# Gate and up behind the third LayerNorm made batch by batch, with four chunks ahead of the shares' spread

## What was changed

The gates of chunks 0 to 2 and the up of chunk 0 are made per batch, in passes of 112 columns: batch 0 behind its own half of LN3, batch 1 behind the other. The logits' passes move between them. EARLY goes from 3 to 4. Eight filler matmuls become three, and the three behind the second turn are gone. The scratch of LN3 and the banks of the spread are others; the fifth spread shares bank 7 with the second and waits for its copy. VectorE's low parts of the weights of ffn slots 0 and 1 are no longer made in one go ahead of the first `hidden`, but inside the loop.

```diff
-EARLY = 3
+EARLY = 4
+HALVED = 3
@@ ln_spare
-        return banks[((0, 1), (0, 1), (3, 4))[m // NB][m % NB]][0:T, 480 + n:481 + n]
+        return banks[m % NB][0:T, 480 + n:481 + n]
@@ spread
-                banks[(5, 6, 7, 0, 1)[i]][:, 0:n * T]...
+                banks[(6, 7, 0, 1, 7)[i]][:, 0:n * T]...
@@ tensor
-            keep_busy(1, banks[2])
+            keep_busy(1, banks[5])
             turn_norm(2 * NB)
-            keep_busy(8, banks[2])
+            keep_busy(3, banks[5])
+
+            def half_high(c, b):
+                unit = ("gate", c)
+                wait_split(pe, unit)
+                pe.wait_ge(ln_hi, 2 * NB + b + 1)
+                for k in range(KD):
+                    matmul_high(pe, gu_bank(c)[:, tok(b)], *weight(unit, k), xt_hi[:, k, tok(b)], k == 0)
+
+            def half_low(c, b):
+                pe.wait_ge(ln_lo, 2 * NB + b + 1)
+                for k in range(KD):
+                    pe.matmul(gu_bank(c)[:, tok(b)], weight(("gate", c), k)[0], xt_lo[:, k, tok(b)], start=False, stop=k == KD - 1)
+
+            def half_up(b):
+                unit = ("up", 0)
+                wait_split(pe, unit)
+                for k in range(KD):
+                    ins = matmul_split(pe, gu_bank(0)[:, TOK + b * T:TOK + (b + 1) * T], *weight(unit, k), xt_hi[:, k, tok(b)], xt_lo[:, k, tok(b)],
+                                       k == 0, k == KD - 1)
+                return ins
...
+            for c in range(HALVED):
+                half_high(c, 0)
+            for c in range(HALVED):
+                half_low(c, 0)
+            turn_norm(2 * NB + 1)
             logits_of(0)
-            turn_norm(2 * NB + 1)
-            keep_busy(3, banks[3])
-            fresh_high(("gate", 0), gu_bank(0)[:, 0:TOK], 2 * NB)
+            half_up(0)
+            half_high(0, 1)
+            half_high(1, 1)
             logits_of(1)
-            fresh_low(("gate", 0), gu_bank(0)[:, 0:TOK], 2 * NB)
+            half_high(2, 1)
+            half_low(0, 1)
+            turn_logits()
+            half_low(1, 1)
+            half_low(2, 1)
+            half_up(1).then_inc(gu_done, 1)
 
             def gate_up(c):
...
+                if c == HALVED:
+                    pe.wait_ge(r_split, 3)
                 for o, kind in ((0, "gate"), (TOK, "up")):
-                    if c == 0 and kind == "gate":
+                    if c < HALVED and kind == "gate":
                         continue
-                    if c == 0 and kind == "up":
-                        turn_logits()
...
-            for c in range(EARLY):
+            for c in range(1, EARLY):
                 gate_up(c)
 
             pe.wait_ge(comb_done, 2)
             for i in range(NSPREAD):
+                if i == NSPREAD - 1:
+                    pe.wait_ge(scale_dve, 1)
@@ vector
-            for c in range(EARLY - 1):
-                split(("ffn", c))
             wait_shares(dve)
...
             for c in range(FCH + LAG):
                 if c < FCH:
                     hidden(c)
-                if c >= EARLY - 1:
-                    split(("ffn", c))
+                split(("ffn", c))
                 if 1 <= c <= FCH:
                     hidden_lo(c - 1)
```

More of the change, by code:

```diff
@@ L476, in spread @@
         return (scale[:, 2 * i:2 * i + 2].rearrange("p e b t -> p (e b) t")[:, 0:n],
-                banks[(5, 6, 7, 0, 1)[i]][:, 0:n * T].rearrange("p (n t) -> p n t", t=T))
+                banks[(6, 7, 0, 1, 7)[i]][:, 0:n * T].rearrange("p (n t) -> p n t", t=T))
     def wait_shares(eng):
```

## The computation

```python
x = x + _L0_xattn_ref(_layernorm(x, axis=-1), ctx, mask, ...)
x = x + _L0_ffn_ref(_layernorm(x, axis=-1), ...)      # LN3 is this _layernorm

# _L0_ffn_ref, x: (2 sequences, 112, 512) on a core
logits = jnp.einsum('bsh,eh->bse', x, gate_w)          # 8 experts
probs = softmax(logits); top_w, top_i = top_k(probs, 2)
combine = one_hot(top_i) * (top_w / sum(top_w))        # share of each expert
h = silu(x @ w_gate[e]) * (x @ w_up[e])                # 8 experts x 352 columns
moe_out = sum over e of combine[e] * (h @ w_down[e])
shared = (silu(x @ sw_gate) * (x @ sw_up)) @ sw_down   # 1408 columns
return moe_out + shared * sigmoid(x @ shared_gate_w)
```

## The kernel as it stood

| | before |
|---|---|
| median of the runs | 396.4 us (396.34 to 417.19) |
| profiled execution, its own time | 398.92 us |
| its span, slowest core (6) | 397.1 us |
| spans of the cores | 393.8 to 397.1 us |
| granted clock, die 0 / die 1 | 0.994 / 0.986 |
| PE busy | 388.2 us (98%) |
| DVE busy | 273.5 us (69%) |
| ACT busy | 234.8 us (59%) |
| POOL busy | 120.1 us (30%) |

### Profiler output for the unedited kernel

How to read it: one execution, slowest core, us unless ns; L and a number is a source line. 1 busy time by engine, 2 the same in 40 slices (tenths; PEclk the granted TensorE clock), 3 DMA queues, 4 the chain that set the end, 5 groups by cost and what they waited for, 6 DMA issues and landing times.

```text
span 397.1 us, 7814 instructions; the slowest of 8 cores (393.8 to 397.1 us)
## 1 busy us (share of the span) xinstructions
PE 388.2 (98%) x2764; PEld 341.8 (86%) x2764; DVE 273.5 (69%) x670; ACT 234.8 (59%) x558; POOL 120.1 (30%) x132
## 2 busy tenths in 40 slices
PE   8999999899999999999999999999999999999996
PEld 8899999655556999889999998799999999999994
DVE  2999998697875655554464467659977777776752
ACT  2897877554644764865666676466555464555540
POOL 3570002166624264874656676110000000000000
PEclk9988999999999899999999999999999999999999
DMA  6975672021316524232222224025655654756201
GB/s 189 309 252 175 193 264 82 0 83 29 132 10 229 160 81 158 56 106 79 84 81 82 85 85 150 1 82 164 231 198 204 191 205 162 237 170 217 94 0 46
DMA packets 11941, 53.19 MB, mean 134 GB/s; under 512 B 2016, under 2 KB 2896, under 8 KB 11904
## 3 DMA queue, kind: packets, MB, share of 16 engines
q1 hardware_dynamic: 11488, 52.47, 40.7%
q10 hardware_dynamic: 416, 0.23, 0.2%
HBM read 52.24 MB, written 0.46 MB: 133 GB/s over the span
## 4 chain that ended last, share of the span: by engine, by line
PE 92%; ACT 2%; DVE 2%; DMA 2%; issue 1%; SPq 0%; POOL 0%; ACTq 0%; DVEq 0%
PE bank L191 25%; PE bank L192 24%; PE bank L193 24%; PE bank L720 7%; PE bank L809 3%; PE bank L668 2%; DMA w_raw<-in_w_dram 2%; PE bank L694 1%; PE bank L742 1%; PE bank L706 1%; ACT w_hi L954 1%; PE bank L680 1%; PE bank L564 1%; PE bank L936 0%; DVE x L1571 0%
## 5 line engine op out<-in xcount | busy, mean ns | idle before, releaser
L191 PE MATMUL bank<-xt,w_hi 128*128 128x224 f32 x464 | 129.5, 279 | 1.0 <-DVE q_lo L1597 1.0
L192 PE MATMUL bank<-xt,w_hi 128*128 128x224 f32 x464 | 128.6, 277 | 0.0
L193 PE MATMUL bank<-xt,w_lo 128*128 128x224 f32 x464 | 128.1, 276 | 0.0
L954 ACT ACTIVATE w_hi<-w_raw 128x512 fp32r<-128x512 f32 x175 | 100.6, 622 | 3.2 <-DMA w_raw<-in_w_dram 3.1
L191 PEld LDWEIGHTS bank<-xt,w_hi 128*128 128x128 f32 x464 | 89.9, 194 | 4.6 <-issue 2.2
L192 PEld LDWEIGHTS bank<-xt,w_hi 128*128 128x128 f32 x464 | 90.0, 194 | 1.7 <-issue 0.2
L193 PEld LDWEIGHTS bank<-xt,w_lo 128*128 128x128 f32 x464 | 90.1, 194 | 0.0
L1226 POOL TENSOR_TENSOR w_lo<-w_raw,w_hi 128x512 fp32r<-128x512 f32 x53 | 68.2, 1306 | 55.6 <-ACT w_hi L954 55.6
L1350 DVE TENSOR_TENSOR w_lo<-w_raw,w_hi 128x512 fp32r<-128x512 f32 x123 | 80.1, 704 | 2.3 <-ACT w_hi L954 2.2
L1195 ACT ACTIVATE silu<-bank 128x224 f32<-128x224 f32 x33 | 11.8, 356 | 52.9 <-PE bank L193 52.9
L1732 DVE TENSOR_TENSOR scaled<-silu,scale 128x224 f32<-128x224 f32 (+3 forms) x41 | 15.9, 389 | 27.6 <-ACT silu L1195 27.5
(11 more groups left out here) (203 smaller groups left out, 765.0 us busy)
## 6 DMA issues: line engine op xcount, KB each, us to landing
w_raw<-in_w_dram SPq DMA_DIRECT2D x63, 768.0 KB, 4.6
w_raw<-in_w_dram SPq DMA_DIRECT2D x3, 256.0 KB, 7.8
c_raw<-in_ctx_t_dram SPq DMA_DIRECT2D x2, 376.0 KB, 6.8
x<-in_x_dram SPq DMA_DIRECT2D x2, 224.0 KB, 3.8
out_dram<-x SPq DMA_DIRECT2D x2, 224.0 KB, 2.4
b_out<-in_b_out_dram SPq DMA_DIRECT2D x1, 224.0 KB, 11.5
par<-in_par_dram ACTq DMA_DIRECT2D x1, 148.0 KB, 3.5
mask_raw<-in_mask_dram SPq DMA_DIRECT2D x1, 82.0 KB, 11.9
```

What stands on the lines that cost most here:

```text
L191: pe.matmul(out, w_hi, x_hi, start=start, stop=False)
L192: pe.matmul(out, w_hi, x_lo, start=False, stop=False)
L193: return pe.matmul(out, w_lo, x_hi, start=False, stop=stop)
L954: act.activation(hi(unit), raw(unit), ACT.Copy).then_inc(hi_done["act"], 1)
```

## Measured

The edit cost 1.7% of the run time.

The changed kernel takes 404.63 us (median of all runs, 403.3 at best) and is slower: the ratio to before is 1.0172, 95% interval 1.0111 to 1.0232. On the 396.4 us of before that is 6.8 us, and by the interval anything from 4.4 to 9.2 us. (A part of the runs of either kernel fell into a slower state that has nothing to do with the change; the ratio leaves them out, the medians do not.) The prediction was 397.4 us, with a range of 395.2 to 399.4.

A forecast was written before the change was run, and what follows sets the result against it. Behind the third LayerNorm TensorE's order of work was taken as the bound. The spread 1.1 us later, less 0.1 us, moves the first down by +1.0 us on 396.4 us: 397.4 us predicted, range 395.2 to 399.4.

The forecast's parts named there:

- What bounds the stretch: TensorE's order of work: Behind the third LayerNorm: TensorE's order of work bounds the kernel, with PE busy 98% of the span.
- A 112-column pass costs between half of a 224-column pass (0.057 us) and a spread transpose (0.092 us), estimated 0.070 us: Ahead of the spread: 96 such passes take 6.7 us, so the spread begins 1.1 us later than before.
- TensorE alone gains 1.6 us: Up to the first down: spread 1.1 us later, but one more chunk, 2.7 us, made ahead; gain 1.6 us.
- The strongest way to the other side: At the first down: VectorE's chain is shorter, TensorE hardly waits, the 1.6 us gain stays; 394.8 us, no chance of its own.
- The chunk made ahead is lost at the first down pass: Spread to first down: h_lo again comes about 7.0 us behind the spread, TensorE idles some 2.3 us.
- The passes behind stay as they were: Behind the changed stretch of about 21 us: the passes stay as they were.
- +1.0 us forecast: At the first down: it moves with the spread, +1.1 - 0.1 = +1.0 us.

## Review

### Why the prediction was wrong

**The main cause of the outcome** is that a matmul pass of 112 columns costs the same 0.111 us as one of 224, when each pass loads its own 128 columns of weights (the trace has one weight load for each matmul, 2796 of both). The change turned 48 passes of 224 columns into 96 of 112, so it added 5.3 us of TensorE's time (48 x 0.111) and got 2.7 us back from fillers and waits that it did away with. The stretch from the third LayerNorm's first turn (its first transpose on TensorE) to the spread (the 18 transposes that spread the experts' shares over the partitions) took 14.13 us before and 19.44 us after, of which one more chunk made ahead is 2.67 us. With only 64 of the 128 weight columns used in the 96 passes, they came 0.058 us apart and the stretch took 14.57 us; with 224-column passes put back, and still one more chunk, it took 16.8 us. The second cause, 1.6 us on five of the eight cores, is a fall of TensorE's clock behind a wait of 2.25 us.

The Trainium skill, "TensorE: Matmul & The Clock Gate", section "LDWEIGHTS (loading the stationary operand)", puts the load of weights at their columns divided by 1.2, in ns. By it 128 columns take an estimated 107 ns and 64 take 53 ns. The traces agree for the FFN's passes: 0.111 us apart with 128 columns of weights, and 0.058 with 64, where moving 112 columns over 10 columns of weights took 0.053 us. They don't agree for the transposes of the spread, which have 128 columns of weights too and start 0.096 us apart; there the measurement decides.

Step by step:

- *What bounds the stretch: TensorE's order of work.* Right. With the halved passes TensorE works without a pause from 249 us to the spread.
- *A 112-column pass costs between half of a 224-column pass (0.057 us) and a spread transpose (0.092 us), estimated 0.070 us.* This is the step that failed. It took the price of a pass to go with the columns that it moves. It is 0.111 us, and 96 x 0.041 = 3.9 us. The upper bound was taken from another kind of operation, the transpose, and the passes cost more than it. The spread came 5.3 us later than before and not 1.1.
- *TensorE alone gains 1.6 us.* It loses 2.6 us: 5.3 us more to the spread for one chunk that is worth 2.7. The strongest way to the other side, 394.8 us, rested on this gain and had no ground.
- *The chunk made ahead is lost at the first down pass, because VectorE's four weight splits now stand between the first two chunks' hidden values and the low part of the first (h_lo), which the down pass needs. So the first down comes about 7.0 us behind the spread, and TensorE idles 2.3 us.* Right: 6.99 us and 2.25 us. (The wait of the spread's fifth part for its bank was put at 0.3 us; the 18 transposes took 0.17 us more than before.) With those four splits moved into the 3.3 us in which VectorE waits for the spread, the first down came 4.58 us behind the spread, with no wait, and the rest took no longer.
- *The passes behind stay as they were.* Wrong on five of eight cores. After the wait the granted clock of their TensorE fell to about half (mean 0.58 and 0.57 over the next 4 us, down passes 0.43 us apart in place of 0.23, thus at the 1.2 GHz level), and from the first down to the end it took 126.2 us in place of 124.5: 1.6 us. The prediction had the idle time and gave it no price beyond itself. With nine filler matmuls in the wait no core lost its clock there.

The sum: +1.0 us forecast, +3.9 us for the passes, +1.6 us for the clock and 0.3 us of small ones ahead of the spread make 6.8 us. The traces show it: from the third LayerNorm's first turn to the end it is 145.7 us before and 152.6 us after on four of the five cores whose clock fell behind the wait (155.1 on the fifth, which lost its clock once more ahead of the spread), and 151.0 on the other three. The whole times agree with it (ratio 1.0172 of 396.4 us), but their interval, 4.4 to 9.2 us, is too wide to confirm such a sum.

What stays open: with the 112-column passes alone, and with the splits moved, the whole times rose by 4.6 and 4.2 us, where the stretches from the third LayerNorm on rose by 3.15 and 2.9. The time of the slowest core also holds what a core lost ahead of that point. In the profiled executions of the changed kernel and its five variants, six of 48 cores came there late, at 249.8 to 251.3 us. Each of the six had waited 1.75 to 3.12 us for ScalarE at 15 to 17 us of the span, in code that no edit touches, and its granted clock fell with the wait. Of the eight cores of before, none had a wait of this length there. Whether that is more than chance no run here tells.

### What to carry to other kernels

Cutting the moving side of a matmul in two saves nothing once a pass takes no longer than the load of its weights: look in the trace at how far apart passes of different widths start, with the same columns of weights, before halving a tile to start it early. Making work ahead of a synchronisation point only pays if the engine that comes behind it is ready sooner too; work it can do while it waits should stand in its program ahead of the wait. A wait of TensorE is to be priced with what the clock may do after it, and where it can't be removed, filler may keep the clock, as it did here on all eight cores.

### What the runs showed of the hardware

- With 128 columns of weights a split pass took 0.111 us for 112 and for 224 moving columns; with 64 columns of weights 0.058 us for 112, with 10 columns 0.053 us.
- A wait of TensorE of 2.25 us was followed by the granted clock's fall from the 2.4 GHz level to the 1.2 GHz level on 17 of 24 cores (the changed kernel, the one with 224-column passes, and the one with 64 weight columns), and on none of the 32 cores at the same place where there was no such wait (before, the halved passes alone, the splits moved, the fillers). Where it fell it cost 1.6 us.
- In the first 18 us of the span, TensorE had 13 waits of 1.6 to 3.1 us on cores of the changed kernel and its variants, and the granted clock fell with 11 of them (to 0.57 from 17 to 21 us on core 7 of the kernel with the halved passes alone). With a wait of 1.75 us on core 1 of the kernel with 224-column passes it did not.
- On one core of the changed kernel and one of the kernel with the halved passes alone, the clock fell ahead of the spread while TensorE was busy all the time (granted clock 0.74 from 260 to 264 us on core 0 of the changed kernel), for 1.6 and 1.2 us. With these two in 32 cores whose front has 112-column passes of 128 weight columns, against none in 16 with 224-column passes, no cause can be named.
- The 18 transposes of the spread took 1.66 us before, 0.096 us from start to start, though they too have 128 columns of weights, each of one broadcast value. That broadcast isn't the reason: LN3's transposes, whose weights are different values, started 0.096 us apart too. Both have weights of 112 rows, where the passes at 0.111 us have 128. Why they are cheaper no run here tells.
